# Masks of the local attention: added to the scores by TensorE, in place of a minimum on VectorE

### What does this kernel compute?

```python
HEADS, DIM_HEAD, WINDOW = 8, 64, 512
def local_attention(q, k, v):          # q times 8; keys and values of the window before and this one
    ...
    sim = jnp.einsum('bhwid,bhwjd->bhwij', bq, bk)
    mask = (i < j) | (i > j + WINDOW) | (j == -1)
    sim = jnp.where(mask, -jnp.finfo(sim.dtype).max, sim)
    attn = jax.nn.softmax(sim, axis=-1)
    out = jnp.einsum('bhwij,bhwjd->bhwid', attn, bv)
# layer: x = x + o @ wo; then layer norm; x = x + (a * gelu(g)) @ w2 + b2
```

### Which lines change?

The masks become 0 and -30000, and TensorE adds them to the scores: for each run and head a product of the 128x128 identity (already in memory) and the mask, accumulated into the score bank behind the bank's key-query products. The minimum on VectorE, its semaphore, and TensorE's wait for it ahead of the values' product are gone. A run that took one VectorE instruction takes two matmuls of 128 or 256 columns.

```diff
@@ tensor_attn, "bank"
+            runs = mask_runs(tl, n)
+            if (g, hp) == (1, 0) and runs:
+                e.wait_ge(*K.c[0]("mul", li))
             for kb, lo, w, col in tl:
...
-                                 start=kb == tl[0][0], stop=kb == tl[-1][0], tile_position=(64 * h, 0))
+                                 start=kb == tl[0][0], stop=not runs and kb == tl[-1][0],
+                                 tile_position=(64 * h, 0))
                     if kb == tl[0][0] and h == 0 and sc_free[at]:
                         m._wait_ge(*sc_free[at])
+            for c, s, k in runs:
+                for h in range(2):
+                    m = e.matmul(S[:, h * 512 + c * 128:h * 512 + (c + k) * 128], K.ident[:],
+                                 sap(A.mul, s * 128, [[1, k * 128]]), start=False, stop=c == runs[-1][0])
             m.then_inc(*K.t_sc.up(...))
@@ tensor_attn, "av"
                 e.wait_ge(*K.a_e(li, g, hp, len(banks) - 1))
-                e.wait_ge(*K.v_m(li, g, hp, masked_banks(banks, n)[-1]))
@@ vector_attn
-        elif name == "edge":
-            g, hp, u = a
-            n = len(groups[g])
-            runs = mask_runs(tiles(n, key_min(g, b_lo))[u], n)
-            if runs:
...
-                for c, s, k in runs:
-                    o = sap(A.pT[hp % 2], u * 1024 + c * 128, [[512, 2], [1, k * 128]])
-                    m = e.tensor_tensor(o, o, sap(A.mul, s * 128, [[0, 2], [1, k * 128]]), ALU.min)
...
-                m.then_inc(*K.v_m.up(li, g, hp, u))
@@ host_prepare
-    mku = np.where(ii[:, None] >= ii[None, :], 3e38, 0.0)
-    mkl = np.where(ii[:, None] <= ii[None, :], 3e38, 0.0)
+    mku = np.where(ii[:, None] >= ii[None, :], 0.0, NEG)
+    mkl = np.where(ii[:, None] <= ii[None, :], 0.0, NEG)
```

More of the change, by code:

```diff
@@ L608, in signals @@
         self.a_ln, self.a_rn, self.g_qn = self.mark("a_ln"), self.mark("a_rn"), self.mark("g_qn")
-        self.t_sc, self.a_e, self.v_m = self.mark("t_sc"), self.mark("a_e"), self.mark("v_m")
+        self.t_sc, self.a_e = self.mark("t_sc"), self.mark("a_e")
         self.t_av, self.v_r, self.v_o = self.mark("t_av"), self.mark("v_r"), self.mark("v_o")
@@ L1069, in mask_runs @@
     return runs
-def masked_banks(banks, n):
-    return [u for u, tl in enumerate(banks) if mask_runs(tl, n)]
 def sync_attn(K, e, plan, li, b_lo):
@@ L1269, in vector_attn @@
                                 ALU.add).then_inc(*K.v_sum.up(li, j))
-        elif name == "edge":
-            g, hp, u = a
-            n = len(groups[g])
-            runs = mask_runs(tiles(n, key_min(g, b_lo))[u], n)
-            if runs:
-                if (g, hp) == (1, 0):
-                    e.wait_ge(*K.c[0]("mul", li))
-                for c, s, k in runs:
-                    o = sap(A.pT[hp % 2], u * 1024 + c * 128, [[512, 2], [1, k * 128]])
-                    m = e.tensor_tensor(o, o, sap(A.mul, s * 128, [[0, 2], [1, k * 128]]), ALU.min)
-                    if c == runs[0][0]:
-                        m._wait_ge(*K.a_e(li, g, hp, u))
-                m.then_inc(*K.v_m.up(li, g, hp, u))
         elif name == "av":
```

### Where does the old version spend its time?

How to read it: one execution, slowest core, us unless ns; L and a number is a source line. 1 busy time by engine, 2 the same in 40 slices (tenths; PEclk the granted TensorE clock), 3 DMA queues, 4 the chain that set the end, 5 groups by cost and what they waited for, 6 DMA issues and landing times.

```text
span 3575.1 us, 46815 instructions; the slowest of 8 cores (3540.7 to 3575.1 us)
## 1 busy us (share of the span) xinstructions
PE 3155.7 (88%) x18442; PEld 1513.6 (42%) x18442; DVE 1520.5 (43%) x2715; ACT 863.2 (24%) x1324; POOL 1092.9 (31%) x988
## 2 busy tenths in 40 slices
PE   5877886778965999999999968888499999999999
PEld 2433442334423444444444533444244444444446
DVE  2556654768852222322232227888332223222222
ACT  1111111546641111111111115666211111111111
POOL 4355546434411122212212115444021222212212
PEclk9989897889987999999999989999699999999999
DMA  9766659777766343343423245767642221212202
GB/s 186 149 158 177 167 156 173 110 158 164 182 171 217 80 103 92 84 100 91 100 73 78 71 111 110 153 158 184 195 174 77 74 86 65 77 70 78 83 30 83
DMA packets 343597, 433.53 MB, mean 121 GB/s; under 512 B 208850, under 2 KB 243922, under 8 KB 342354
## 3 DMA queue, kind: packets, MB, share of 16 engines
q1 hardware_dynamic: 291138, 327.23, 32.6%
q0 software_dynamic: 38736, 70.27, 12.9%
q10 hardware_dynamic: 13504, 33.03, 2.8%
HBM read 303.30 MB, written 173.02 MB: 133 GB/s over the span
## 4 chain that ended last, share of the span: by engine, by line
PE 73%; DVE 10%; DMA 4%; SPq 3%; ACT 3%; issue 3%; ACTq 2%; POOL 2%; POOLq 0%; DVEq 0%
PE m_pu L1483 35%; PE m_pd L1498 18%; PE a_pr L1157 5%; PE p_qp L786 4%; PE p_yp L840 3%; DVE a_pT L1279 2%; PE a_pr L1223 2%; PE a_av L1206 1%; ACTq L1590 1%; ACT a_pT L1348 1%; DMA wA<-WkT 1%; PE p_yp L770 1%; DVE p_den L895 1%; PE a_sc L1179 1%; DVE a_nr L1268 1%
## 5 line engine op out<-in xcount | busy, mean ns | idle before, releaser
L1483 PE MATMUL m_pu<-wA,m_w1b 128*128 128x512 bf16 (+3 forms) x4752 | 978.6, 367 | 0.0
L1483 PEld LDWEIGHTS m_pu<-wA,m_w1b 128*128 128x128 bf16 x4752 | 463.3, 98 | 495.3
L1603 ACT ACTIVATE wA<-m_pu,m_b1c 128x512 bf16<-128x512 f32 (+3 forms) x378 | 250.7, 664 | 1612.3 <-PE m_pu L1483 1612.2
L1157 PE MATMUL a_pr<-wA,a_xT 128*128 128x512 bf16 x1744 | 446.5, 399 | 74.2 <-DMA a_xT<-xlb 30.2
L1498 PE MATMUL m_pd<-m_w,m_h 128*128 128x512 bf16 x2208 | 506.0, 379 | 0.0
L1557 DVE SCALAR_TENSOR_TENSOR m_h<-m_pu,m_b1c,wA 128x512 bf16<-128x512 f32 (+3 forms) x288 | 207.7, 721 | 653.5 <-ACT wA L1603 653.4
L1348 ACT ACTIVATE a_pT<-a_sc,a_nb 128x1024 bf16<-128x1024 f32 (+1 forms) x344 | 362.1, 1102 | 167.7 <-PE a_sc L1179 166.6
L1498 PEld LDWEIGHTS m_pd<-m_w,m_h 128*128 128x128 bf16 x2208 | 213.6, 98 | 246.3
L1620 POOL TENSOR_TENSOR m_rs<-m_rs,mhalf 128x1 f32<-128x1 f32 x69 | 39.4, 571 | 907.2 <-DVE m_rs L1539 907.2
L1483 PE MATMUL m_pu<-wA,w1a 128*128 128x512 bf16 (+3 forms) x1440 | 302.3, 372 | 8.7 <-DVE m_h L1557 7.0
L1279 DVE TENSOR_TENSOR a_pT<-a_pT,a_mul 128x256 bf16<-128x256 bf16 (+1 forms) x476 | 251.8, 566 | 112.2 <-ACT a_pT L1348 111.9
(11 more groups left out here) (115 smaller groups left out, 2908.7 us busy)
## 6 DMA issues: line engine op xcount, KB each, us to landing
xfsp<-p_xf SPq DMA_DIRECT2D x39, 512.0 KB, 3.0
a_xr<-xfsp SPq DMA_DIRECT2D x35, 512.0 KB, 5.2
xasp<-a_xr SPq DMA_DIRECT2D x35, 512.0 KB, 3.7
m_xr<-xasp SPq DMA_DIRECT2D x35, 512.0 KB, 5.7
xlsp<-m_xr SPq DMA_DIRECT2D x35, 512.0 KB, 3.4
a_xr<-xlsp SPq DMA_DIRECT2D x35, 512.0 KB, 5.3
xbsp<-a_xr SPq DMA_DIRECT2D x35, 512.0 KB, 3.7
m_xa<-xasp SPq DMA_DIRECT2D x34, 512.0 KB, 5.5
```

The lines of the kernel that those rows point to most:

```text
L1157: m = e.matmul(Z[:, :], T[:, kc * 128:(kc + 1) * 128], A.wqkv[:, kc * 1536 + s * 512:kc * 1536 + s * 512 + 512], start=kc == 0, stop=kc == 7)
L1483: m = e.matmul(M.PU[at][:, lo:w], M.w1_cols(kc, pr * 256 + part * 128), M.hT[gi % 2][:, kc * 512 + lo:kc * 512 + w], start=kc == 0, stop=k ...
L1603: e.activation(ge[:, lo:w], M.PU[at + 1][:, lo:w], AF.Gelu, bias=M.b1c[:, 2 * pr + 1:2 * pr + 2])._wait_ge(*K.t_up(li, gi, pr, 1)).then_in ...
```

### How fast was the old version?

| what | value |
|---|---|
| time, median of 3 runs | 3582.03 us (3581.82 to 3740.11) |
| the profiled execution's own time | 3576.64 us |
| its span, slowest core | 3575.1 us (cores 3540.7 to 3575.1) |
| TensorE matmul busy over the span | 3155.7 us (88%) |
| VectorE busy | 1520.5 us (43%) |
| ScalarE busy | 863.2 us (24%) |
| GpSimd busy | 1092.9 us (31%) |
| granted TensorE clock, cores' means | 0.946 to 0.953 |
| chain that ended last, by engine | TensorE 73%, VectorE 10%, DMA 4%, SyncE's queue 3%, ScalarE 3% |

### What was predicted before the run?

The prediction took TensorE to bound the kernel, with idle time in the two attentions. Mask products at +63 us and returning idle time at -55 us summed to +8 us: 3590 us, range 3550 to 3625 us.

### Did it help?

Run time stayed within half a per cent, up by 0.26%.

| | before | after |
|---|---|---|
| median of 20 runs | 3581.71 us | 3589.84 us |
| ratio of after to before | | 1.0026, 95% interval 1.0018 to 1.0035 |
| the profiled execution's span | 3575.1 us | 3586.3 us |

The change makes the kernel slower by 0.26%, about 9 us. (Runs in which one die's cores were held at a lower clock are left out of this ratio and of all that follow.)

What follows compares the result with a forecast made beforehand.

Steps and rivals of the forecast that it cites:

- TensorE bounds, but is not full in the attentions: In the two attentions TensorE bounds, yet stands idle for 56 us of 347 and 86 us of 575.
- The products cost 63 us on the engine that bounds: 952 added mask matmuls on TensorE cost 59 us at full clock, 63 us at the granted 0.94; weight loads should hide.
- Idle time that comes back: TensorE's waits in the attentions: 35 us of 52 us for VectorE's scaling go, perhaps 20 us more elsewhere.
- the scaling queues behind minimums: On VectorE, the accumulator's scaling that TensorE waits for stands behind minimums of up to 1.3 us.
- The first queries' transposes come sooner: Sooner transposes of first queries, with products freed earlier by VectorE, give back perhaps 20 us of TensorE's idle time.
- The sum, +8 us: Whole kernel: +63 us of mask products less 55 us of returning idle time gives +8 us.
- The other side: VectorE paces the attentions' dense parts; of 142 us idle all but about 30 closes, 110 us return: 3535 us.

Runs made afterwards that it cites:

- both forms: The kernel before with VectorE's minimums kept and the mask products of 0 and -30000 put on TensorE as well; ratio 1.0074 to the kernel before.

### Why was the prediction right, and where it was not?

**The outcome.** The change trades 252 us of VectorE's time for work on TensorE, the engine that bounds the kernel. The work alone, with the minimums kept on VectorE, made the kernel 27 us slower (ratio 1.0074, 1.0045 to 1.0103). The relief alone, with no masks at all, made it 43 us faster (0.9881, 0.9860 to 0.9901). Together they give not -16 us but +9 us (1.0026). With the products in place the relief is worth 17 us (1.0074 to 1.0026); with VectorE relieved the products cost 52 us (0.9881 to 1.0026).

The traces split the attentions' part of this. The table has both attentions, in us, means of the 6 cores with complete records. "Work" is TensorE's busy time weighted by the granted clock, "low clock" what the busy time lost to a lower clock, and the three columns behind the duration add up to it.

| kernel | duration | work | low clock | idle |
|---|---|---|---|---|
| before | 909.1 | 708.4 | 52.5 | 148.2 |
| no masks (relief alone) | 873.9 | 705.5 | 42.3 | 126.0 |
| minimums and products (products alone) | 941.8 | 793.3 | 35.3 | 113.1 |
| after | 922.8 | 790.9 | 35.5 | 96.4 |
| after, masks as 64-row products | 914.3 | 760.2 | 43.8 | 110.3 |
| after, every mask product twice | 963.0 | 851.6 | 24.7 | 86.6 |

That is the main cause of the measured time: the change puts 82.5 us of work on TensorE and gets back 51.8 us of idle time and 17.0 us of low clock, so that 13.7 us are left (12.1 us over all 8 cores, 9 us in the kernel's own time). The work simply adds up (85 us with the products alone, 3 us less with the relief alone, 82 us together). What is won back doesn't: the two alone sum to -2 us and together make +14 us, and of these 16 us 10 are low clock (10 and 17 us won back alone, 17 together) and 5.5 idle time (22 and 35 us alone, 52 together). The other 9 us between -16 and +9 lie outside what the traces split, within the intervals of the ratios.

**Point by point.**

- *"TensorE bounds, but is not full in the attentions"*: right. 148 us of idle time in both attentions, mean of the cores, became 96 us. In the dense part of the attention TensorE is busy for 47.25 of every 50 us with the products, against 44 to 45.5 us before.
- *"The products cost 63 us on the engine that bounds"*: the busy time did grow by 65 us, but more than one term happened to give that. The columns alone cost 59 us at full clock, as counted: issuing every mask product twice added 61 us of work. Not counted was the change between 64-row and 128-row products: 0.23 us for each pair of masked banks, 31 us for 136 pairs. With 64-row masks (the same half of each mask added twice), which avoid it, TensorE's work was 31 us less. Also not counted was the granted clock, which rose from 0.910 to 0.932 in the first attention and from 0.936 to 0.960 in the second. That gave back 17 us of busy time. 59 + 31 - 17 is 73, against 65 measured; the rest isn't accounted for, as matmul ends are modelled.
- *"Idle time that comes back: two thirds of the 52 us of waiting for VectorE's scaling, and 20 us more, in sum 55 us"*: the size was right (52 us), the source was wrong. This is the step that failed. It took all of it as VectorE's relief. The products alone, with VectorE as busy as before, already took 35 us of idle time away (148 to 113 us); the relief alone took 22 us away (to 126 us). The wait for the scaling went from 52 to 33 us on core 5, 19 us and not 35, and for the most part not by the relief: without the minimums it was still 47.9 us, with the minimums and the products 37.5 us. The reading that the scaling queues behind minimums was wrong for the dense part. In each group there it queues behind rotary products and a reduction of 1.21 us; the wait is 2.84 us with and without the minimums, and 2.08 us once mask products stand ahead of it in TensorE's order. What the relief did take away were waits for the minimum itself (13.2 us on core 5, now none) and for projection tiles that VectorE frees. *"The first queries' transposes come sooner"* did not happen: TensorE's wait for transposed queries in attention 0, mean of the 8 cores, was 26 us before, 28 us after and 31 us with no masks.
- *The sum, +8 us for a measured +9*: right, with +65 and -52 for the forecast +63 and -55. It was partly luck: two uncounted terms of the price, the changes of form and the clock, largely offset each other, and the credit came mostly from the products themselves. Read as two separate effects it would have misjudged each half: a forecast of +63 us for the products alone was measured as +27, and -55 us for the relief alone as -43.
- *The other side, VectorE sets the pace of the dense parts, 3535 us*: its premise failed. With no minimums and no products the kernel took 3542.8 us, but 126 of the 148 us of idle time stayed, where it has all but 30 us go. In the groups of the dense part in which the clock held, taking the minimums away saved 2.5 us of 46.14 (0.7 of 44.31 us at the least), and with the products in place nothing (47.59 and 47.58 us in the median, with and without the minimums).

### What carries over to other kernels?

Don't add up what an engine's relief gives and what new work on another one costs, each priced alone, if both win back the same waits and the same low clock: here -43 and +27 made +9. Work moved onto the bounding engine is paid in part from its idle time and its low clock, and less so the less is left of them: 33 of 85 us arrived with VectorE untouched, 49 of 85 with VectorE relieved. Before a wait for an engine is credited to work that is taken off it, look at what stands ahead of the awaited instruction in that engine's order; here it was a reduction and not the minimums. And when small full-array products are put between products that use half the rows, count the changes of form and not only the columns: two products of 128 columns between two score banks cost as much in changing (0.23 us) as four of them do in columns (0.22 us).

### What did the runs show of the hardware?

**The granted clock follows how gapless TensorE is.** No kernel here touched the clock, yet in the two attentions it was 0.910 / 0.936 before, 0.914 / 0.948 with no masks, 0.925 / 0.950 with 64-row masks, 0.927 / 0.964 with both forms, 0.932 / 0.960 after the change, and 0.950 / 0.971 with the products twice. Most of the loss lies where the engine waits often, at the start and the end of a stage. Core 7 in attention 0, view of windows (the last number but two is the clock), the kernel before and the one with the products twice; the second stretch ends where the kernel's stage has 27 us left:

```profile
720.00:770.00 50.00, 38.57 (x299) 18.41 (x300) 31.63 (x63) 22.98 (x32) 16.73 (x16) 0.84 0.82 181
...
970.00:1020.00 50.00, 35.74 (x326) 16.14 (x327) 29.77 (x70) 25.81 (x31) 8.99 (x6) 0.82 0.66 181
```

```profile
720.00:770.00 50.00, 37.32 (x346) 19.81 (x344) 17.80 (x34) 21.71 (x30) 16.92 (x16) 0.90 0.86 177
...
1002.00:1052.00 50.00, 44.67 (x501) 25.09 (x499) 19.43 (x42) 28.68 (x34) 10.82 (x8) 0.97 0.70 168
```

Work added to a stage with waits is thus partly paid by the clock that it keeps up. In the dense part a fall follows the one long wait of a group, or doesn't: of the waits there, on 8 cores, 44 of 78 were followed by one at 2.84 us before and 48 of 72 at 2.84 us with no masks, 79 of 79 at 2.40 us with 64-row masks, 20 of 79 at 2.08 us after, and 6 of 71 at 1.63 us with the products twice. After the change a group whose wait was followed by a fall took 49.05 us in the median, and one where the clock held 47.58 us, so a fall costs 1.5 us. The length of the wait alone doesn't decide it, as waits of 2.84 us were followed by a fall less often than 2.40 us; what does is open.

The Trainium skill has two levels of this clock under "TensorE: Matmul & The Clock Gate", Part 1, 1.2 GHz when idle and 2.4 GHz when busy. This case's trace agrees: of the 50 us from 970 us on, with their mean of 0.82, core 7 spent 17.5 us at half of the full clock, and the projections' matmuls last 379 ns at the median and 634 ns at most.

**The column's price holds.** The Trainium skill gives, under "TensorE: Matmul & The Clock Gate", Part 1, 55.6 ns from one 128-column product to the next at the full clock; the second copy of the products agrees, as two full banks took 1.21 us from the first score product to the projection with four more products, for 0.99 us without them, 55 ns each.
